# Edge counts of a graph layer: whole 1280-wide one-hots turned afterwards, against 320-wide ones that give the turned counts at once

## The chip, the cores and the metric

The kernel runs on one core of one Trainium2 chip. The metric is the device time of one execution in microseconds. The median of three runs before the change is 847.5 us (846.54 to 847.93).

## What is computed

1250 nodes with 512 features, 20000 edges sorted by their target `dst`. A two-layer graph convolution is followed by a mixture of eight experts. Only the graph part bears on the change:

```python
h = x @ W                                  # x is layer-normed, 1250 x 512
deg = segment_sum(ones, col, n)            # edges into each node, with one self-loop each
dis = where(deg > 0, rsqrt(deg), 0.0)
msg = h[row] * (dis[row] * dis[col])[:, None]
out = segment_sum(msg, col, n) + b         # twice, with relu between
# then: x = x + out; layernorm; router, top 2 of 8 experts, fc1, silu gate, fc2, weighted sum
```

The kernel writes the two segment sums as products with one matrix of counts, CT[source, target] = number of edges from source to target, plus one on the diagonal. CT is made once, from one-hots of the edge numbers, and used twice.

## The kernel before

Nodes lie in NT = 10 tiles of P = 128, NP = 1280 places with the padding. Edges lie in ET = 159 groups of 128, one edge to a partition, in EG = 3 groups to a turn of a loop (GE = 53). All engines run in one block of hand-ordered queues that wait on semaphores; a second block with the experts starts when every engine has left the first.

Stage 1, until about 57 us. VectorE splits `dst` into a tile number (`blk_f`) and a place in the tile (`dst_f`), makes `flags` (L689), one line per tile that says which edges lie in it, then runs the layer norm of ten tiles (`stats` L701, `rsqrt`, `xn` L751). Between the tiles it makes `hot_d` (L707) in seven parts: for every group a 128 x 128 one-hot of the target. TensorE turns xn (L383) and multiplies it by W1 (L400); ScalarE copies the result to `h`. `ranges()` finds, for each tile, the first and last turn with edges in it.

Stage 2, the count loop. For each of the ten target tiles VectorE masks the sources (`src_m`, L767), loads two bounds into registers (L769, L770), and loops (L771) over the turns; for each of three groups in a turn it writes a 1280-wide one-hot of the source (`hot_s`, L775). TensorE loads the same bounds (L425, L426), opens the sums with the diagonal (L435), and in its own loop (L439) does three 512, 512 and 256 wide bf16 products with `hot_d` as stationary operand (L446) and a one-wide one with `flags` for the degree (L449). After a tile ScalarE copies the counts to `Cs` (L623), TensorE transposes them by 128 x 128 pieces (`ct_block`, L420), ScalarE copies them twice (L611, L613) and GpSimd forms the rest `CTlo` (L352).

Stage 3. The last tile's counts are turned, `dis` is made from the degrees, ScalarE and VectorE form `hhi` (L631) and `hlo` (L801), and TensorE reads the flag `many_i`, branches (L374) and starts the first aggregation (`aggregate1`, L486).

Later: h1 @ W2 (L506), the second aggregation (L521) with residual and layer norm on VectorE and a store of each normed tile to `expert_inputs` (L291), then the load of six weight chunks (`raw`, L294), the routing on VectorE, the stores of the residual (L300), and the experts (L1148).

Of the kernel before, what the change touches and what calls it, by code (L numbers as in the profile page):

```python
# [15 lines left out]
F32 = mybir.dt.float32  # L16
# [16 lines left out]
EG = 3  # L33
GE = -(-EDGES // (EG * P))
ET = EG * GE
# [5 lines left out]
PARTS_AT = (1, 3, 4, 6, 7, 8, 9)  # L41
# [9 lines left out]
def build(nc, x, src, dst, W1, b1, W2, b2, rw, rb, wall, fc1b, fc2b, out):  # L51
    rows_dram = nc.dram_tensor("expert_inputs", (N + P, D), F32).ap()

    with ExitStack() as ctx:
# [21 lines left out]
        rows_stored = sem("rows_stored")  # L76
# [7 lines left out]
def graph_block(nc, outer, env):  # L84
# [7 lines left out]
    with ExitStack() as ctx:  # L92
# [7 lines left out]
        with (nc.sbuf_tensor("hot_d", [P, ET, P], BF16) as hot_d,  # L100
              nc.sbuf_tensor("flags", [P, NT * ET], BF16) as flags):
            pass
        with (nc.sbuf_tensor("hhi", [P, NT, D], F32R) as hhi,
              nc.sbuf_tensor("hlo", [P, NT, D], F32R) as hlo,
              nc.sbuf_tensor("dis_bc", [P, NP], F32) as dis_bc):
            pass
        sb("raw_place", [P, CH, CW], F32)


        with nc.sbuf_tensor("CTx", [P, NT, NP], F32) as CTx:  # L110
            pass
        CT = sb("CT", [P, NT, NP], F32R)
        CTlo = sb("CTlo", [P, NT, NP], FP8)


        with (nc.sbuf_tensor("cwT", [3 * EX, NT, P], F32R) as cwT,
              nc.sbuf_tensor("fc2b_sb", [3 * EX, D], F32) as fc2b_sb,
              nc.sbuf_tensor("fc2b_hi", [3 * EX, D], F32R) as fc2b_hi,
              nc.sbuf_tensor("fc2b_lo", [3 * EX, D], F32) as fc2b_lo,
              nc.sbuf_tensor("fc2b_3", [3 * EX, D], F32R) as fc2b_3):  # L120
            pass
        with nc.sbuf_tensor("h1hi", [P, KD, NP], F32R) as h1hi:
            pass
        h = sb("h", [P, NT, D], F32)
        with (nc.sbuf_tensor("hot_s", [P, EG, NP], BF16) as hot_s,
              nc.sbuf_tensor("eyez", [P, 2 * NP], BF16) as eyez,
              nc.sbuf_tensor("iota", [P, NP], FP16) as iota,
              nc.sbuf_tensor("src_i", [P, ET], I32) as src_i,
              nc.sbuf_tensor("dst_i", [P, ET], I32) as dst_i):
            pass  # L130
        with nc.sbuf_tensor("ranges_row", [1, 2 * NP], F32) as spare:
            pass
        with nc.sbuf_tensor("h1lo", [P, KD, NP], F32R) as h1lo:
            pass
        h1T = sb("h1T", [P, KD, NP], F32)
        xn1 = h1T[:, :, :].rearrange("p a b -> p (a b)").rearrange("p (t d) -> p t d", t=NT)
# [16 lines left out]
        with nc.sbuf_tensor("Wlo", [P, KD, D], F32R) as Wlo:  # L153
            pass
        Wg = sb("Wg", [P, KD, D], F32)
        with nc.sbuf_tensor("Whi", [P, KD, D], F32R) as Whi:
            pass
        Cs = sb("Cs", [P, NP], F32)
        xn = sb("xn", [P, 2, D], F32)
        xnT = sb("xnT", [P, 2, KD, P], F32)  # L160
        diag = xnT[:, :, :, :].rearrange("p a k n -> p (a k) n")
        b2_bc = sb("b2_bc", [P, D], F32)
        src_f = sb("src_f", [P, ET], F32)
        dst_f = sb("dst_f", [P, ET], FP16)
        blk_f = sb("blk_f", [P, ET], F32)
        src_m = sb("src_m", [P, ET], F32)
# [10 lines left out]
        deg = sb("deg", [P, NT], F32)  # L177
# [18 lines left out]
        rng_i = sb("rng_i", [1, 2, NT], I32)  # L196
# [9 lines left out]
        pool_made = sem("pool_made")  # L206
        flags_made = sem("flags_made")
        flags_summed = sem("flags_summed")
        ranges_made = sem("ranges_made")
        dve = sem("dve")  # L210
        var_made = sem("var_made")
        root_made = sem("root_made")
# [150 lines left out]
        def _(pe):  # L363
# [22 lines left out]
            for t in range(NT + 1):  # L386
                if t < NT:
                    pe.wait_ge(xn_made, t + 1)
                    if t >= 2:
                        pe.wait_ge(xnT_made, t - 1)  # L390
# [962 lines left out]
```

## Time and profile before

| | |
|---|---|
| time, median of 3 | 847.5 us |
| profiled execution | 847.87 us, its span 846.1 us |
| granted TensorE clock, mean | 0.958 |
| busy share of PE / PEld / DVE / ACT / POOL | 92% / 69% / 62% / 31% / 15% |
| first count product to last | 57.45 to 197.2 us |
| first product of the first aggregation | 211.3 us |
| experts start | 385.8 us |

PE is TensorE's products, PEld its weight loads, DVE VectorE, ACT ScalarE, POOL GpSimd. A q behind an engine is its sequencer, the part that reads instructions, computes registers and branches. The page's slices show PE at 9 tenths or more in nearly all of the span, with dips at the start, at about 200 us and from 340 to 420 us. All times in the rows are from the start of the span.

### The profile page before, as it was taken

The page shows a single profiled execution, that of the slowest core. Times are in us where ns is not written, and L with a number is a line of the kernel's source. Part 1 is how long each engine was busy: PE and PEld are TensorE (multiplying, and loading weights), DVE is VectorE, ACT ScalarE, POOL GpSimd, SP SyncE. Part 2 cuts the span into 40 slices and gives each one's busy share as a digit, 9 for nine tenths or more (in the row PEclk, how much of TensorE's full clock was granted, in tenths as well). Part 3 has the DMA queues.
Part 4 walks back from the last instruction along what each step waited for, and adds up shares of the span by engine and source line. Part 5 has one row for each costly group of instructions (what it writes and reads, how often), then busy time and mean ns, then how long its engine had stood idle before and what let it go on. Part 6 is the DMA issues. An engine that isn't in the chain of part 4 may idle for free.

```text
span 846.1 us, 11820 instructions
## 1 busy us (share of the span) xinstructions
PE 778.8 (92%) x3813; PEld 580.5 (69%) x3813; DVE 525.8 (62%) x877; ACT 265.4 (31%) x377; POOL 129.7 (15%) x107
## 2 busy tenths in 40 slices
PE   4999989884999999667899999999999999999994
PEld 2445544442888888555788788878788888788883
DVE  7989888885433466579633664745767767336332
ACT  1310123246433111204422444424455444223211
POOL 3000022243000000002111121211112221112111
PEclk9999999997999999757899999999999999999998
DMA  6010000000000001449024618348558492151211
GB/s 217 1 50 0 0 1 1 1 0 2 1 1 1 4 38 51 176 200 359 17 37 161 236 26 303 107 102 307 194 204 284 151 347 38 26 174 38 31 31 25
DMA packets 20583, 83.41 MB, mean 99 GB/s; under 512 B 3074, under 2 KB 3330, under 8 KB 13376
## 3 DMA queue, kind: packets, MB, share of 16 engines
q1 hardware_dynamic: 14832, 69.52, 21.6%
q0 software_dynamic: 5712, 13.37, 8.5%
q8 instruction: 24, 0.39, 0.2%
q14 instruction: 15, 0.12, 0.1%
HBM read 70.69 MB, written 12.20 MB: 98 GB/s over the span
## 4 chain that ended last, share of the span: by engine, by line
PE 51%; DVE 2%; issue 0%; ACT 0%; POOL 0%; DVEq 0%; POOLq 0%; ACTq 0%
PE ps L1148 47%; PE ps L1128 4%; DVE wlo_a L1246 1%; POOL out L1087 0%; DVE a L1261 0%; ACT ysb L1193 0%; DVE xlo L1236 0%; ACT t L1208 0%; DVE t L1252 0%; ACT xhi L1197 0%; DVEq L1046 0%; DVEq L1045 0%; DVEq L1259 0%; DVEq L1251 0%; DVEq L1256 0%
## 5 line engine op out<-in xcount | busy, mean ns | idle before, releaser
L775 DVE TENSOR_SCALAR hot_s<-iota,src_m 128x1280 bf16<-128x1280 f16 x186 | 118.3, 658 | 19.8 <-PE ps L449 14.6
L446 PE MATMUL ps<-hot_s,hot_d 128*128 128x512 bf16 x558 | 111.5, 343 | 10.2 <-DVE hot_s L775 10.1
L1148 PE MATMUL ps<-whi,xlo 128*128 128x512 f32 x384 | 108.8, 405 | 0.0
L1148 PE MATMUL ps<-whi,xhi 128*128 128x512 f32 x384 | 106.2, 398 | 0.7 <-ACT xhi L1197 0.7
L1148 PEld LDWEIGHTS ps<-whi,xhi 128*128 128x128 f32 x384 | 72.5, 189 | 18.6 <-ACT xhi L1197 1.1
L1210 ACT ACTIVATE ahi<-ps 128x512 fp32r<-128x512 f32 x48 | 28.7, 598 | 178.2 <-PE ps L1128 178.2
L1148 PEld LDWEIGHTS ps<-whi,xlo 128*128 128x128 f32 x384 | 71.5, 191 | 15.6
L1246 DVE TENSOR_TENSOR wlo_a<-raw,whi 128x2048 fp32r<-128x2048 f32 x33 | 74.4, 2288 | 9.3 <-ACT whi L1202 9.3
L1252 DVE TENSOR_TENSOR t<-ps,bias 128x512 f32<-128x512 f32 x48 | 33.1, 690 | 63.9 <-PE ps L1148 63.8
L1148 PE MATMUL ps<-wlo_a,xhi 128*128 128x512 f32 x256 | 71.4, 401 | 0.0
L1094 POOL DMA_INDIRECT xg<-expert_inputs,next_i x25 | 26.9, 1075 | 289.1 <-DVE next_i L1241 289.1
L1087 POOL DMA_INDIRECT out<-ysb,row_i x25 | 56.9, 2278 | 78.4 <-ACT ysb L1193 78.4
L446 PEld LDWEIGHTS ps<-hot_s,hot_d 128*128 x558 | 40.3, 97 | 41.0 <-issue 14.6
L1265 DVE TENSOR_TENSOR alo<-ps,ahi 128x512 fp32r<-128x512 f32 x48 | 33.2, 691 | 55.4 <-ACT ahi L1210 55.4
L352 POOL TENSOR_TENSOR CTlo<-xn,CT 128x512 fp8e4<-128x512 f32 (+1 forms) x30 | 35.8, 1220 | 162.1 <-ACT CT L613 162.1
L1148 PE MATMUL ps<-whi,alo 128*128 128x512 f32 x192 | 58.4, 405 | 0.0
L1148 PEld LDWEIGHTS ps<-wlo_a,xhi 128*128 128x128 f32 x256 | 49.2, 192 | 12.1
L1202 ACT ACTIVATE whi<-raw 128x2048 fp32r<-128x2048 f32 x31 | 56.9, 1905 | 0.0
L1148 PE MATMUL ps<-whi,ahi 128*128 128x512 f32 x192 | 55.3, 410 | 0.0
L1257 DVE TENSOR_TENSOR a<-ps,bias 128x512 f32<-128x512 f32 x48 | 33.1, 689 | 33.6 <-PE ps L1148 33.6
L1208 ACT ACTIVATE t<-t 128x512 f32<-128x512 f32 x48 | 30.1, 628 | 54.0 <-DVE t L1252 54.0
L1148 PE MATMUL ps<-wlo_a,ahi 128*128 128x512 f32 x152 | 41.6, 395 | 0.0
(214 smaller groups left out, 1147.6 us busy)
## 6 DMA issues: line engine op xcount, KB each, us to landing
raw<-in_wall SPq DMA_DIRECT2D x33, 1024.0 KB, 6.0
raw_b<-in_wall SPq DMA_DIRECT2D x15, 1024.0 KB, 6.0
bias<-in_fc1b SPq DMA_DIRECT2D x8, 1024.0 KB, 8.5
xres<-in_x SPq DMA_DIRECT2D x3, 768.0 KB, 6.1
expert_inputs<-h1T SPq DMA_DIRECT2D x9, 256.0 KB
out<-xres SPq DMA_DIRECT2D x9, 256.0 KB
Wg<-in_W SPq DMA_DIRECT2D x2, 1024.0 KB, 8.1
xg<-expert_inputs,next_i POOLq DMA_INDIRECT x26, 3.4
```

The costliest lines, as they stand in the source:

```text
L352: pool.tensor_tensor(CTlo[:, 4 * q:4 * q + m, b * P:(b + 1) * P], xn[:, n % 2, 0:m * P].rearrange("p (k n) -> p k n", k=m), CT[:, 4 * q:4 ...
L446: pe.matmul(o[:, lo:hi], to_tile, source[:, lo:hi], start=False, stop=False, skip_group_check=True)
L775: v.tensor_scalar(hot_s[:, j, :], iota[:, :], src_m[:, bass.ds(EG * i + j, 1)], None, ALU.is_equal)\
L1087: pool.indirect_dma_start(out, bass.IndirectOffsetOnAxis(row_i[:, :], 0), ysb[:, :], None, compute_op=ALU.add).then_inc(y_added, 16)
L1128: tr = pe.transpose(to[:, k * P:(k + 1) * P], of[:, k * P:(k + 1) * P], ident[:, :])
L1148: mm = pe.matmul(o, l[:, k, :], w(e, c)[:, k, :], start=start and n == 0, stop=stop and n == len(steps) - 1)
L1202: act.activation(chunk(upper(e, c)), loaded(e, c), ACT.Copy).then_inc(hi_act, 1)
L1208: act.activation(t1[:, q, :], t1[:, q, :], ACT.Silu).then_inc(sl_made, 1)
L1246: v.tensor_tensor(chunk(lower(e, c)), loaded(e, c), chunk(upper(e, c)), ALU.subtract)\
L1252: v.tensor_tensor(t1[:, q, :], bank(2 * q), bias[:, e % 2, q, 0, :], ALU.add)\
L1257: v.tensor_tensor(a[:, q, :], bank(2 * q + 1), bias[:, e % 2, q, 1, :], ALU.add)\
L1265: v.tensor_tensor(alo[:, q, :, :].rearrange("p k n -> p (k n)"), bank(4 + q), ahi[:, q, :, :].rearrange("p k n -> p (k n)"), ALU.subtract)\
```

## The change

The matrix of counts is made turned, CT[source, target], and in NB = 40 blocks of B = 32 targets instead of 10 tiles of 128:

- The source number is split: its low seven bits (`slo_f`) pick one of 128 places, its tile number goes into a `key` together with the target: key = HOTW * block + 32 * source tile + (dst mod 32), HOTW = 320.
- `stat_s` (128 places x 157 groups, edge group innermost) is the stationary one-hot of the source's place. It is made on VectorE by one `tensor_scalar` per place, 128 of them with 157 elements each, in five parts. `hot_dlo` (32) and `hot_blk` (40) are made in the same way; 157 products of these two give the degrees ahead of the loop.
- In the loop VectorE writes one 320-wide one-hot per group (`hot`, eight slots) and TensorE does one product 320 wide with `stat_s[:, :, i]`, a stationary operand with a step of 157 elements. A turn of the loop is one group. Bounds are loaded eight at a time, one call for four blocks.
- ScalarE copies the block's 320 sums from PSUM straight into CT (or into `CTx`, when a count is large). `Cs`, `ct_block`, `CTlo` and GpSimd's part go.
- Since the degrees are known early, `hhi` and `hlo` of seven node tiles are made before the loop (PE_EARLY = 7) and the x @ W1 of the other three lies inside it, a quarter per block.
- Buffers are laid out by hand in one `arena`. The six weight chunks are loaded before the stores of the normed rows, not after them, and `xn1` has four slots with a wait for the store of the tile four before.

The sorted edges give 196 pairs of a group and a block with edges in it (the sum over the 40 blocks, 26, 11, 9, 8, 7 and so on down to 3 and 1), against 186 groups in 62 turns before.

```diff
-EG = 3
-GE = -(-EDGES // (EG * P))
-ET = EG * GE
+ET = -(-EDGES // P)
+B = 32
+NB = NP // B
+HOTW = NT * B
+HOTS = 8
+DVE_PARTS = 5
+PE_EARLY = 7
...
+        def block_bounds(engine, b):
+            _, v = nc.values_load_multi_w_load_instructions(
+                rng_i[0:1, b:b + 4, :].rearrange("p b q -> p (b q)"), engines=[engine], min_val=0, max_val=ET,
+                bass_reorder=False,
...
             sp.wait_ge(h_ps, 2 * NT)
             for i in range(3):
                 sp.dma_start(fc2b_sb[i * EX:(i + 1) * EX, :], fc2b).then_inc(fc2b_in, 16)
+            for c in range(CH):
+                sp.dma_start(raw[:, c, :], wall[c, :, :]).then_inc(raw_in[c], 16)
...
-            sp.wait_ge(agg2_ps, NT)
-            for c in range(CH):
-                sp.dma_start(raw[:, c, :], wall[c, :, :]).then_inc(raw_in[c], 16)
...
+            def degrees(a, b):
+                pe.wait_ge(deg_hot_made, 1)
+                for i in range(a, b):
+                    mm = pe.matmul(bank(0)[0:B, 0:NB], hot_dlo[:, :, i], hot_blk[:, :, i],
+                                   start=(i == 0), stop=(i == ET - 1))
...
             n_hot = pe.alloc_register("pe_hot")
             pe.reg_mov(n_hot, 0)
+            at_hot = pe.alloc_register("pe_slot")
             pe.wait_ge(ranges_made, 1)
-            pe.wait_ge(hot_d_made, len(PARTS_AT))
-            pe.sem_inc(hot_free, EG)
...
+            pe.wait_ge(many_found, 1)
+            pe.wait_ge(stat_dve, DVE_PARTS)
+            pe.wait_ge(hhi_made, PE_EARLY - 1)
+            pe.wait_ge(hlo_made, PE_EARLY - 1)
+            pe.wait_ge(pool_made, 18)
+            pe.sem_inc(hot_free, HOTS)
+
+            for b in range(NB):
+                if b % 4 == 0:
+                    bounds = block_bounds(mybir.EngineType.PE, b)
+                first, last = bounds[b % 4]
+                o = bank(b % 4)
+                if b >= 4:
+                    pe.wait_ge(ct_made, b - 3)
+                t, r = b // PER, b % PER
+
+                pe.matmul(o[:, t * B:(t + 1) * B], eye_b[:, :], eye_b[:, r * B:(r + 1) * B],
+                          start=True, stop=False, skip_group_check=True)
                 with pe.Fori(first, last) as i:
...
+                    pe.reg_add(n_hot, n_hot, 1)
+                    pe.reg_alu(at_hot, n_hot, HOTS - 1, op=ALU.bitwise_and)
+                    s = nc.s_assert_within(pe.snap(at_hot), 0, HOTS - 1,
+                                           skip_runtime_bounds_check_because="masked to its low bits")
+                    pe.wait_ge(hot_made, n_hot)
+                    pe.matmul(o[:, 0:HOTW], stat_s[:, :, bass.ds(i, 1)].rearrange("p n a -> p (n a)"),
+                              hot[:, bass.ds(s, 1), :].rearrange("p a n -> p (a n)"),
+                              start=False, stop=False, skip_group_check=True).then_inc(hot_free, 1)
+                pe.matmul(o[:, 0:1], eye_b[:, :], zero_b[:, :], start=False, stop=True,
                           skip_group_check=True).then_inc(counts_ps, 1)
...
+                late = PE_EARLY + b // KD
+                if late < NT:
+                    mm = h_quarter(late, b % KD)
+                    if b % KD == KD - 1:
+                        mm.then_inc(h_ps, 1)
+                    if b % KD == 1 and late + 2 < NT:
+                        turn_x(late + 2)
...
+            def one_hot(out, of, a, b):
+
+                for c in range(a, b):
+                    f = v.tensor_scalar(out[:, c, :], of[:, :], float(c), None, ALU.is_equal)
+                return f
...
+                with v.Fori(first, last) as i:
+                    v.reg_add(n_hot, n_hot, 1)
+                    v.reg_alu(at_hot, n_hot, HOTS - 1, op=ALU.bitwise_and)
+                    s = nc.s_assert_within(v.snap(at_hot), 0, HOTS - 1,
+                                           skip_runtime_bounds_check_because="masked to its low bits")
+                    v.wait_ge(hot_free, n_hot)
+
+                    v.tensor_scalar(hot[:, bass.ds(s, 1), :].rearrange("p a n -> p (a n)"), iota[:, :],
+                                    key[:, bass.ds(i, 1)], float(-HOTW * b), ALU.subtract, ALU.is_equal)\
+                     .then_inc(hot_made, 1)
+                late = PE_EARLY + (b - KD) // KD
+                if b >= KD and b % KD == 1 and late < NT:
+                    lower_h(late)
```

## Rows read from the trace of the kernel before

**Rows 1.** The page: the span, and busy time, share and instructions of TensorE.

```profile
span 846.1 us, 11820 instructions
PE 778.8 (92%) x3813; PEld 580.5 (69%) x3813; DVE 525.8 (62%) x877; ACT 265.4 (31%) x377; POOL 129.7 (15%) x107
```

**Rows 2.** Stretch: us; busy PE, PEld, DVE, ACT, POOL; clock, DMA share, GB/s.

```profile
100.00:197.00 97.00, 86.55 (x574) 46.44 (x573) 81.48 (x123) 31.35 (x64) 29.45 (x24) 1.00 0.00 1
202.00:211.00 9.00, 2.75 (x11) 1.94 (x11) 5.05 (x14) 7.48 (x16) 3.44 (x4) 0.50 0.01 3
```

**Rows 3.** Timeline of TensorE: loop's first and last products, first of the aggregation.

```profile
57.45 0.70 PE L435 MATMUL ps<-eyez 128*128 128x512 bf16 x3
...
197.17 0.16 PE L451 MATMUL ps<-eyez 128*128 128x1 bf16 x1
...
211.28 4.58 PE L486 MATMUL ps<-CT,hhi 128*128 128x512 f32 x10 [5.84 <-ACT hhi L631]
215.69 2.43 PE L486 MATMUL ps<-CT,hlo 128*128 128x512 f32 x10
```

**Rows 4.** TensorE's loop, its sequencer: ns min/median/max, first and last start us.

```profile
L439 PEldq ALU_OP  x62: 32/32/32, 58.7 to 196.6; - x62
L439 PEldq COMPARE_BRANCH  x62: 76/212/250, 58.8 to 196.7; - x62
...
L439 PEldq COMPARE_BRANCH  x1: 213/213/213, 60.9 to 60.9; - x1
L439 PEldq FUSED_REGOPS  x1: 41/41/41, 61.2 to 61.2; - x1
...
L446 PEldq FUSED_REGOPS  x1: 55/55/55, 61.3 to 61.3; - x1
...
L449 PEldq FUSED_REGOPS  x1: 42/42/42, 61.4 to 61.4; - x1
```

**Rows 5.** One turn of VectorE's loop, the same columns; then three 1280-wide one-hots.

```profile
L771 DVEq COMPARE_BRANCH  x1: 62/62/62, 88.8 to 88.8; - x1
L771 DVEq FUSED_REGOPS  x1: 51/51/51, 89.0 to 89.0; - x1
...
56.93 1.48 DVE L775 TENSOR_SCALAR hot_s<-iota,src_m 128x1280 bf16<-128x1280 f16 x3 [1.89 <-issue]
```

**Rows 6.** TensorE's loads of the loop bounds, one value each, by line.

```profile
L425 PEldq TENSOR_LOAD <-rng_i x10: 298/302/495, 54.8 to 186.3; - x10
```

**Rows 7.** The branch ahead of the aggregation, and a PSUM copy of 256 columns.

```profile
L374 PEldq COMPARE_BRANCH  x2: 3703/3705/3707, 207.5 to 285.9; - x2
...
200.46 0.38 ACT L611 ACTIVATE xn<-ps 128x256 f32<-128x256 f32 x1 [0.52 <-POOL CTlo L352]
```

**Rows 8.** Products of TensorE ahead of the loop, and ten small pairs of the routing.

```profile
25.63 3.60 PE L400 MATMUL ps<-Wg,xnT 128*128 128x512 f32 x8
...
359.17 0.41 PE L547 MATMUL ps<-mem_b,ones_b 128*128 128x8 bf16 x10
```

**Rows 9.** By line: weight loads of the count products, mean ns of one.

```profile
L446 PEld LDWEIGHTS ps<-hot_s,hot_d 128*128 x558 | 40.3, 97 | 41.0 <-issue 14.6
```

**Rows 10.** VectorE's one-hots, limits and `hlo`: by line, by source line, and timeline.

```profile
L707 DVE TENSOR_TENSOR hot_d<-iota,dst_f 128x2944 bf16<-128x2944 f16 (+1 forms) x7 | 22.3, 3181 | 0.0
...
L720 DVE TENSOR_REDUCE ranges_row<-ps 1x530 f32<-1x1590 f32 x1 | 1.8, 1794 | 0.0
L727 DVE SCALAR_TENSOR_TENSOR ranges_row<-ranges_row 1x530 f32<-1x530 f32 x2 | 1.4, 695 | 0.0
...
L689 DVE TENSOR_SCALAR flags<-blk_f x10: 174/252/1279, 4.8 to 7.2; 128x159 bf16<-128x159 f32 x10
...
207.49 6.93 DVE L801 SCALAR_TENSOR_TENSOR hlo<-h,dis,hhi 128x512 fp32r<-128x512 f32 x10 [1.87 <-ACT hhi L631]
```

**Rows 11.** Timeline after the second aggregation: residual stores, the first expert.

```profile
371.83 13.47 SPq L300 DMA_DIRECT2D out<-xres  x10
...
385.83 1.94 PE L1128 MATMUL ps<-ident,xg 128*128 128x128 f32 x8 [1.97 <-PEq L92]
```

More of the change, by code:

```diff
@@ L75, in build @@
         raw_in = [sem(f"raw_in{c}") for c in range(CH)]
[L76 removed]
+        rows_stored = [sem(f"rows_stored{i}") for i in range(4)]
         next_set = sem("next_set")
@@ L97, in sem @@
             return ctx.enter_context(nc.semaphore(name))
[L100 to L111, printed above, removed]
@@ L259, in graph_block, with all_rows_stored @@
         flat = ps[:, :, :].rearrange("p b n -> p (b n)")
+        def block_bounds(engine, b):
+            _, v = nc.values_load_multi_w_load_instructions(
+                rng_i[0:1, b:b + 4, :].rearrange("p b q -> p (b q)"), engines=[engine], min_val=0, max_val=ET,
+                bass_reorder=False,
+                skip_runtime_bounds_check_because="the bounds are held to 0 .. ET where they are made")
+            return [(nc.s_assert_within(v[2 * q], 0, ET - 1, skip_runtime_bounds_check_because="under the end"),
+                     v[2 * q + 1]) for q in range(4)]
+        def all_rows_stored(eng):
+            for i in range(4):
+                eng.wait_ge(rows_stored[i], 16 * len(range(i, NT, 4)))
         block = ctx.enter_context(nc.Block())
@@ L464, in spread_dis @@
+            large = pe.value_load(many_i[0:1, 0:1], min_val=0, max_val=1)
             def spread_dis():
@@ L632, in _ @@
+            with act.If(large != 0):
+                counts_out(CTx)
+            with act.Else():
+                counts_out(CT)
             act.wait_ge(disbc_ps, NT)
@@ new lines, in _ @@
+            stats_of(0, 1)
+            v.wait_ge(root_made, 1)
+            norm(0)
+            normed(0)
+            normed(1)
+            v.wait_ge(pool_made, 1)
+            degree_places()
+            normed(2)
+            groups_used()
+            stats_of(1, 2)
+            v.wait_ge(root_made, 2)
+            norm(1)
+            normed(3)
+            limits()
+            v.wait_ge(deg_ps, 1)
+            v.tensor_copy(degs[:, :], bank(0)[0:B, 0:NB]).then_inc(degs_made, 1)
+            normed(4)
@@ L798, in _ @@
-            v.wait_ge(h_made, NT)
-            for t in range(NT):
-                v.wait_ge(hhi_made, t + 1)
-                v.scalar_tensor_tensor(hlo[:, t, :], h[:, t, :], dis[:, t:t + 1], hhi[:, t, :],
-                                       ALU.mult, ALU.subtract).then_inc(hlo_made, 1)
+            at_hot = v.alloc_register("v_slot")
+            for b in range(NB):
+                if b % 4 == 0:
+                    bounds = block_bounds(mybir.EngineType.DVE, b)
+                first, last = bounds[b % 4]
+                with v.Fori(first, last) as i:
+                    v.reg_add(n_hot, n_hot, 1)
[9 more added lines that the diff above has]
+                    lower_h(late)
```

588 lines of the change are left out of this document (315 added, 273 removed).

## The prediction, made before the changed kernel ran

> **What bounds the kernel now.** I read the page first: TensorE is busy for 92% of the span [rows 1], so the graph part and the experts both hang on what TensorE does or waits for. The stretch view then cuts out the count loop: from 100 to 197 us TensorE is busy 86.6 of 97 us and VectorE 81.5 of 97, at the full granted clock of 1.00 (2.4 GHz) [rows 2]. It is a stage in which both engines are nearly full with real work. The timeline gives its ends: first product at 57.45, last at 197.17, first aggregation product at 211.28 [rows 3]. So stage 1 is 57.5 us, the loop 139.7 us, and the turn to the aggregation 14.1 us. These three are what the change rewrites; I carry them as one date, the start of the aggregation, 211.3 us.
>
> The point that decides lies below the busy rows. A loop whose body holds one product needs a turn of the sequencer for every product, and a sequencer's registers and branches aren't counted as busy. So I read the sequencer rows of both loops [rows 4, 5].
>
> **The loop, turns.** On TensorE a taken branch lasts 0.212 us. In one turn the branch starts at 60.9, the register work at the loop's top at 61.2 and the one that holds the wait for the one-hot at 61.3 [rows 4]. The durations of an all-sequencer turn are 0.212 + 0.041 + 0.055 + 0.032 = 0.34 us; between one such instruction and the next lie some 0.06 us (61.2 plus 0.041 to 61.3, and so on), with the weight load and the product sent in one of the gaps. Four gaps make 0.25, so a turn with one product can't be under 0.59 us. Before, three groups shared a turn and each had 0.53 us of real product work, so this was hidden. The change adds four register operations per turn (the mask and its copy, and the address of a second operand that moves, a product and a sum); the step from 0.042 for the smaller group of operations to 0.055 for the larger [rows 4] prices one at 0.013, so 0.05 in all. I take 0.65 us with a little for the rest. VectorE's turn is shorter: branch at 88.8, top at 89.0 [rows 5], about 0.5, with the additions 0.56; its one-hot of 320 is a quarter of one that starts every 0.465 us (three in 1.48, the last 0.55 long) [rows 5], so 0.2 to 0.3. Nothing of the engines' work binds, TensorE's sequencer does: 196 turns x 0.65 = 127.4 us, against 139.7 for the whole loop before.
>
> **The loop, blocks.** Forty starts and ends instead of ten. Each has the leaving branch, the diagonal product, the closing one, and the loop's setup: about 0.3 over a turn, less 0.14 because the last branch isn't taken (0.076 against 0.212) [rows 4]; I take 0.2, x 40 = 8 us. Each fourth block loads eight bounds. A load of one value takes 0.302 [rows 6], and the bounds check behind it is now switched off. No row shows a load of eight: from below it is one such load, 0.36 with its gap, from above eight, 2.9 us. I take 1.2, nearer to one, because the words are adjacent and asked for in one call: x 10 = 12 us (3.6 to 29). The copies to CT are 320 columns from PSUM, near the 0.38 for 256 [rows 7], on ScalarE with four banks in rotation: hidden. A tile of x @ W1 is eight products in 3.60 us [rows 8], so each of the twelve quarters in the loop is 0.9; a block of five turns is 3.4 us of sequencer with 0.7 of products, so they are covered; were they not, 11 us. The loop is 127 + 8 + 12 = 147.4 us.
>
> **The stationary operand with a step.** In the loop each weight load reads 128 elements 314 bytes apart. Contiguous it lasts 97 ns [rows 9], and no row has a stepped one. Below 0.5 us it is hidden under the turn of 0.65. If each element cost what eight adjacent ones do, it would be 8 x 0.097 = 0.78 and with a product of 0.13 not hidden behind it the pace would be 0.9. That is a rival below.
> The Trainium skill, SBUF — State Buffer (the note on cachelines under the port mapping), says that consecutive reads within one 16-byte line run at full rate and each read that crosses to a new line pays; by that rule every element of this operand pays, and it speaks against "edge groups innermost". How much it pays no row here shows.
>
> **Stage 1.** VectorE sets its end now and after. Removed up to 57.45: `hot_d` 22.3 in seven parts, `flags` 2.7 (4.8 to 7.2 and the last one's own length), the reduction over them 1.8, `ranges()` 3.8 (two steps of 0.695, two much like them, six small) [rows 10], and the 1.9 in which VectorE was idle and loaded its bounds [rows 5]: 32.5. Added: 200 one-hots of 157. Ten of `flags`, 159 wide from f32, go from 4.8 to 7.2 with one of 1.28 among them [rows 10], so the others start every 0.16 or so; a 16-bit source should halve the 0.08 that the elements take, so 0.12 (bounds 0.11 and 0.16; at one element a cycle 0.24): 24.0 us. New splits 0.9, some twenty small operations for blocks in use and limits 4.2, `dis` and the test for large counts 2.1, seven `hlo` that used to come after the loop at 0.69 (ten in 6.93) [rows 10] 4.9. And VectorE now waits in order for the degrees: TensorE has three tiles of xn and x @ W1 at some 4.3 each (3.60 and the turns) [rows 8] and 157 small pairs. Ten such pairs took 0.41 [rows 8], so 0.04 each from below; 0.10 if the weight load isn't hidden; at 0.06 they make 9.4 and VectorE waits some 6 us (0 to 15). Sum 42.1, so stage 1 ends at 57.5 - 32.5 + 42.1 = 67 us. TensorE, with seven tiles instead of ten, is through about 9 us before that, so it is not what ends stage 1.
>
> **The turn to the aggregation.** Gone from the path are the transposes of the last tiles, `dis`, and the first `hhi`. What is left: the last copy, 0.5 with its signals, and then the branch of L374, which took 3.70 us just ahead of the first product [rows 7] and is started only when all counts are in. The timeline blames `hhi` for the 5.84 us before the first product [rows 3], but the branch started at 207.5 and so ran to 211.2 [rows 7]. Nothing in the change takes it away, so 4.7 instead of 14.1 us.
>
> **After that.** From 202 to 211 us the clock is granted at 0.50 (1.2 GHz) with TensorE busy 2.75 of 9 us [rows 2], and the first ten products take 4.58 where the next take 2.43 [rows 3]. The changed kernel too reaches the aggregation after a gap, and out of a loop with far less product time; I count no difference. Should the clock fall within the loop, 0.13 becomes 0.27 and stays under the turn. The six weight chunks go out ahead of the second aggregation instead of behind it, but the experts start at 385.83 behind the residual stores that end at 385.3 [rows 11], so an earlier arrival is worth 0. The normed rows' stores queue behind 6 MB on SP; xn1's wait is for a store four tiles (over 20 us) before: 0.
>
> **Sum.** 67.0 + 147.4 + 4.7 = 219.1 against 211.3: plus 7.8. The profiled execution is 847.87 (span 846.1 and 1.8 around it), 0.4 over the median: 847.9 + 7.8 = 855.7, so 856 us. Stage 1 loses 9.5, the loop 7.7, the turn to the aggregation gives back 9.4. About 0.2% (1.7 us) is what a measurement can tell from no change.
>
> **Rivals.** A: the registers are cheaper than charged. Place: TensorE's turn and its loads of bounds. If the four added operations cost nothing beyond the floor of 0.59 and a load of eight costs one round trip, 196 x 0.06 + 8.4 = 20 us fall away: 836 us, faster. It decides at 7.8 + 1.7 us saved: at my bounds, a turn of 0.60. For it: groups of operations are fused in the rows; against: each larger group is longer. 0.25.
> B: the weight load with a step binds, pace 0.9: 196 x 0.25 = 49 us, 905 us. From a load of 0.52 on it counts. 0.12.
> C: loads one by one at 2.9 and register operations not fused (0.09 each for two): 17 + 35 = 52, each alone half as much, 872 to 908 us. 0.15.
> D: the 157-wide one-hots don't reach the fast rate: 200 x 0.12 = 24 us, 880 us. 0.07.
> E: the turns aren't paid because the sequencers run ahead, and the loop goes at the engines' 0.35: 147.4 - 59, 797 us. Against it: the sequencer's instructions come in order and each turn needs a branch. This is the case in which the change does what its smaller products suggest; seen from it, my forecast says the change doesn't. 0.04.
> F: branches are cheaper than read. At half the taken branch's 0.212 the pace is 0.55, 20 us less, 836 us. 0.03.
> The Trainium skill, Advanced Engine Details and Errata (Control Flow Timing), has a compare-and-branch at about 108 ns; by that figure F would hold on TensorE, but the row says 0.212, and the row decides.
>
> **Chances.** My forecast, 848 to 864 us, 0.34. Faster by over 0.2%: A, E and F, 0.32, less 0.02 of A that ends close to zero, 0.30. Within: these 0.02 and 0.04 of the forecast's lower edge, 0.06. Slower: its other 0.30 with B, C and D, 0.64. Range 834 to 900 us: it takes in A, C alone and D, and leaves out E and the far end of B and C.
>
> **What would show it.** Right: the products of the loop about 0.65 us apart with TensorE busy under half of the stage, VectorE's one-hots starting at the same pace, the loop from 67 to 214 us, and 3.7 us of branch ahead of the aggregation. Wrong: a pace under 0.59 (E, F), weight loads over 0.5 us (B), TENSOR_LOAD rows of over 2 us per four blocks or extra sequencer rows in a turn (C), one-hots over 0.2 us apart (D), or a change after the aggregation starts, which I put at none.

## The result, and the profile after

The changed kernel takes 890.0 us (887.6 to 890.9 in four runs) where the kernel before takes 847.7: the ratio is 1.050, 95% interval 1.047 to 1.052. The profiled execution has a span of 889.1 where it was 846.1, so 43.0 us are to be found. The forecast was 856.

The page of the changed kernel, the lines that answer to [rows 1]:

```profile
span 889.1 us, 12142 instructions
PE 767.3 (86%) x3372; PEld 561.1 (63%) x3372; DVE 459.9 (52%) x1073; ACT 238.3 (27%) x327; POOL 92.3 (10%) x84
```

Every engine has less work than before, TensorE by 11.5 us and VectorE by 65.9, and the kernel is slower. The time is in stretches in which every engine has gaps. The timeline of TensorE in the changed kernel, at the places that [rows 3] and [rows 11] show for the kernel before:

```profile
82.72 0.48 PE L513 MATMUL ps<-hot,stat_s 128*128 x1 [0.35 <-issue]
...
250.94 0.48 PE L513 MATMUL ps<-hot,stat_s 128*128 x1 [0.28 <-issue]
...
255.35 4.11 PE L548 MATMUL ps<-CT,hhi 128*128 128x512 f32 x10 [3.92 <-issue]
259.29 2.44 PE L548 MATMUL ps<-CT,hlo 128*128 128x512 f32 x10
...
428.89 1.94 PE L1261 MATMUL ps<-ident,xg 128*128 128x128 f32 x8 [1.97 <-PEq L96]
```

The aggregation starts at 255.4 instead of 211.3, 44.1 later, and the first expert at 428.9 instead of 385.8, 43.1 later. So all of the loss has happened by the start of the aggregation, and what lies behind it moved by 1 us. The stretch from 82 to 251 us and parts of it (columns as in [rows 2]):

```profile
82.00:251.00 169.00, 109.67 (x303) 41.01 (x303) 61.02 (x200) 19.37 (x43) 0.00 (x0) 0.55 0.02 7
...
82.00:107.00 25.00, 14.36 (x30) 4.54 (x31) 8.74 (x30) 0.44 (x1) 0.00 (x0) 0.50 0.00 0
107.00:168.00 61.00, 46.73 (x122) 17.95 (x121) 24.41 (x79) 6.56 (x14) 0.00 (x0) 0.62 0.00 0
```

VectorE is busy for 36% of the loop, TensorE for 65%, and that at a granted clock of 0.55. The loop before had both at 84 to 89% at a clock of 1.00 [rows 2]. One whole turn of TensorE's loop, 190.6 to 191.3 us, its sequencer by line (columns as in [rows 4]), with the product's weight load:

```profile
L507 PEldq FUSED_REGOPS  x1: 41/41/41, 190.7 to 190.7; - x1
L507 PEldq ALU_OP  x1: 36/36/36, 191.1 to 191.1; - x1
L507 PEldq COMPARE_BRANCH  x1: 208/208/208, 191.2 to 191.2; - x1
...
L509 PEldq ALU_OP  x1: 36/36/36, 190.8 to 190.8; - x1
...
L510 PEldq MOVE  x1: 37/37/37, 190.8 to 190.8; - x1
...
L513 PEldq FUSED_REGOPS  x1: 64/64/64, 190.9 to 190.9; - x1
L513 PEld LDWEIGHTS ps<-hot,stat_s x1: 140/140/140, 191.1 to 191.1; 128*128 x1
```

The order in time is: the loop's top (190.65), the AND of L509 (190.75), the copy of L510 (190.85), the address and the wait of L513 (190.94), weight load and product (191.06), the index's step (191.09), the branch (191.19), the next top (191.45). That is 0.80 us for one product. The AND and the copy stand in the stream as instructions of their own, at 0.10 us each. Sorted by the forecast's terms:

| up to | forecast | measured | missed by |
| --- | --- | --- | --- |
| end of stage 1 | 67.0 | 82.2 | +15.2 |
| loop | 147.4 | 169.2 | +21.8 |
| turn to the aggregation | 4.7 | 3.9 | -0.8 |

The loop's 169.2 are 196 turns of 0.81 (158.8), ten loads of eight bounds, and 2 us in block 0, where VectorE is slower than TensorE (below); the rest is under 2. The loads:

```profile
L287 PEldq TENSOR_LOAD <-rng_i x10: 588/592/792, 81.3 to 241.6; - x10
```

### The profile page after: what moved, and what is told of

Read it like the earlier page. It is cut to its first block, busy times and chain, and to the rows that moved or that the text cites. A ratio compares the mean times of both kernels' runs of the same rounds, so it can differ in the third digit from the quotient of the medians.

```text
span 889.1 us, 12142 instructions
## 1 busy us (share of the span) xinstructions
PE 767.3 (86%) x3372; PEld 561.1 (63%) x3372; DVE 459.9 (52%) x1073; ACT 238.3 (27%) x327; POOL 92.3 (10%) x84
## 4 chain that ended last, share of the span: by engine, by line
PE 49%; DVE 2%; issue 0%; ACT 0%; POOL 0%; DVEq 0%; POOLq 0%; ACTq 0%
PE ps L1281 45%; PE ps L1261 4%; DVE wlo_a L1379 1%; POOL out L1220 0%; DVE a L1394 0%; ACT ysb L1326 0%; DVE xlo L1369 0%; ACT t L1341 0%; DVE t L1385 0%; ACT xhi L1330 0%; DVEq L1179 0%; DVEq L1178 0%; DVEq L1392 0%; DVEq L1384 0%; POOLq L1251 0%
## 5 line engine op out<-in xcount | busy, mean ns | idle before, releaser
L513 PE MATMUL ps<-hot,stat_s 128*128 x196 | 87.2, 465 | 56.5 <-issue 29.0
L922 DVE TENSOR_SCALAR hot<-iota,key 128x320 f16 x196 | 59.3, 303 | 102.4 <-PE ps L513 74.9
L513 PEld LDWEIGHTS ps<-hot,stat_s 128*128 x196 | 27.4, 144 | 113.8 <-issue 113.0
L427 PE MATMUL ps<-Wg,xnT 128*128 128x512 f32 x80 | 57.1, 855 | 7.7 <-ACT xnT L654 3.4
L691 ACT ACTIVATE CT<-ps 128x320 fp32r<-128x320 f32 x40 | 17.5, 437 | 144.5 <-PE ps L516 144.5
```

Of the source, the lines that this page charges most:

```text
L427: return pe.matmul(bank(H_BANKS[t]), xnT[:, t % 2, k, :], Wg[:, k, :], start=(k == 0), stop=(k == KD - 1))
L513: pe.matmul(o[:, 0:HOTW], stat_s[:, :, bass.ds(i, 1)].rearrange("p n a -> p (n a)"), hot[:, bass.ds(s, 1), :].rearrange("p a n -> p (a n)" ...
L922: v.tensor_scalar(hot[:, bass.ds(s, 1), :].rearrange("p a n -> p (a n)"), iota[:, :], key[:, bass.ds(i, 1)], float(-HOTW * b), ALU.subtrac ...
```

## Experiments on the loop

Three readings were set against each other. S: the pace is that of TensorE's instruction stream, and each register operation that isn't fused costs a slot of it. E: the product sets it, at the half clock. V: VectorE's one-hots set it. Unless it says otherwise a number is the start of the first aggregation product, 255.4 in the changed kernel; the stage before the loop ends between 80.1 and 83.0 in them, and where that matters the loop's own length to the first aggregation product stands beside it (173.2 in the changed kernel).

**More register work on TensorE.**

```diff
+                    pe.reg_alu(more, n_hot, HOTS - 1, op=ALU.bitwise_and)
```

> One more register operation (a second AND into a register that nobody reads) in every turn of TensorE's counting loop. Theory S (the loop goes at the pace of TensorE's instruction stream, in which each register operation that is not fused takes 0.095 us): the 170 turns in which TensorE did not wait for VectorE go from 0.80 to 0.90, so the aggregation starts some 16 us later, at 271, and the span is 905; block 0, where VectorE's turn of 0.90 sets the pace, stays as it is. Theory E (the product itself, 0.47 on average at the half clock, sets the pace): 0. Theory V (VectorE's one-hots set the pace): 0.

It took 889.1 us, no change. But the trace shows only one ALU_OP between the loop's top and the copy: the result was read by nobody, so the operation was dropped when the program was compiled. The run tells nothing of the price, only that the instructions in the trace have to be looked at before a zero is believed. It tells something else. With the same instructions as the changed kernel its loop up to the aggregation is 2.1 us shorter, 171.1 from the opening product at 82.56 to 253.64: steady turns take 0.79 and 0.83 in place of 0.80 and 0.84.

```profile
247.64 0.48 PE L515 MATMUL ps<-hot,stat_s 128*128 x1 [0.31 <-issue]
248.43 0.48 PE L515 MATMUL ps<-hot,stat_s 128*128 x1 [0.30 <-issue]
```

So the loop has two paces for the same instructions, some 0.013 us a turn apart; what chooses between them stays open. A loop that is 2 us shorter, at turns of 0.79 and 0.83, needs no edit to explain it. Each experiment was run once, the last version five times. The next run uses the result of its operation.

```diff
-                    pe.reg_alu(at_hot, n_hot, HOTS - 1, op=ALU.bitwise_and)
+                    pe.reg_alu(more, n_hot, 1023, op=ALU.bitwise_and)
+                    pe.reg_alu(at_hot, more, HOTS - 1, op=ALU.bitwise_and)
```

> As pe_op, but with an operation that is used: the turn's number goes through an AND with 1023 and then through the AND with 7, so both must run. Theory S (each unfused register operation of TensorE's turn takes 0.095): turns from 0.80 to 0.90 where VectorE does not set the pace, 0.095 x 170 = 16 us; block 0 unchanged at 0.90; the aggregation starts at 271, span 905. Theory E (the product sets the pace): 0. A third possibility, F: the two ANDs are fused into one instruction, then less than 5 us.

```profile
L510 PEldq ALU_OP  x196: 36/36/39, 81.6 to 266.3; - x196
...
L511 PEldq ALU_OP  x196: 32/32/32, 81.7 to 266.4; - x196
...
271.52 3.77 PE L550 MATMUL ps<-CT,hhi 128*128 128x512 f32 x9 [4.33 <-issue]
```

Both ANDs run, 0.1 us apart, and the aggregation starts at 271.5, 16.2 later, although the loop starts 0.9 earlier; the time is 907.0. An instruction of 32 ns costs the kernel 17 us in its 196 turns. That is S, within a microsecond or two; E and V had 0.

**The same on VectorE.** The edit is the same in VectorE's loop alone.

> The same doubled AND, in VectorE's turn alone. Theory S: VectorE's own turn goes from 0.67 to 0.76, still under TensorE's 0.80, and so costs nothing in blocks 1 to 39; in block 0, where its turn is 0.90, it costs 0.09 x 26 = 2 us: the aggregation starts at 257 to 258. Theory V (VectorE's loop sets the pace): 0.09 x 196 = 17 us.

```profile
255.15 2.08 PE L548 MATMUL ps<-CT,hhi 128*128 128x512 f32 x4 [4.40 <-issue]
```

The aggregation starts at 255.2 and the time is 890.3. The loop to the aggregation is 175.1, 1.9 more: 1.5 in block 0, and 0.5 between the last product and the aggregation. The stage before it happened to end 2.1 earlier. V, which had 17, is out.

**A register operation less.**

```diff
-                    s = nc.s_assert_within(pe.snap(at_hot), 0, HOTS - 1,
+                    s = nc.s_assert_within(pe.snap(at_hot, donate=True), 0, HOTS - 1,
```

and the same on VectorE.

> The slot's register is handed to the product and to the one-hot as it is, without the copy (the MOVE goes in both engines' loops; nothing else changes and the counts stay right). Theory S: TensorE's turn 0.80 - 0.095 = 0.71, VectorE's 0.67 - 0.08 = 0.59: 16 us less in blocks 1 to 39 and 2 less in block 0: the aggregation starts at 237 to 239, span 871 to 873. Theory E: 0. If each MOVE runs beside something else: less than 5.

```profile
235.81 4.64 PE L548 MATMUL ps<-CT,hhi 128*128 128x512 f32 x10 [4.16 <-issue]
```

871.1 us: 19 us less for one MOVE of 36 to 37 ns in each engine's loop, with the same products at the same half clock (their median is 480 ns, against 481). It is a microsecond or two more than S forecast, of which 1.0 is in the stage before.

**A product of half the width.**

```diff
-                    pe.matmul(o[:, 0:HOTW], stat_s[:, :, bass.ds(i, 1)].rearrange("p n a -> p (n a)"),
-                              hot[:, bass.ds(s, 1), :].rearrange("p a n -> p (a n)"),
+                    pe.matmul(o[:, 0:HOTW // 2], stat_s[:, :, bass.ds(i, 1)].rearrange("p n a -> p (n a)"),
+                              hot[:, bass.ds(s, 1), :].rearrange("p a n -> p (a n)")[:, 0:HOTW // 2],
```

> The product of each turn covers 160 of the 320 places (the counts of the source blocks 5 to 9 are left out; two short products ahead of the loops give the unused columns a value). One-hots, registers and loops stay. Theory S: the turn stays at 0.80 and the aggregation starts at 255 as in the changed kernel, within 2 us; only the mean length of a product falls, from 0.47 to about 0.3. Theory E: the pace falls with the product, by 0.15 to 0.2 a turn, some 25 to 35 us. Theory V: 0.

The line of the product, in the changed kernel and here (the last two numbers of the first part are busy us and mean ns):

```profile
L513 PE MATMUL ps<-hot,stat_s 128*128 x196 | 87.2, 465 | 56.5 <-issue 29.0 <-DVE hot L922 26.9
```

```profile
L516 PE MATMUL ps<-hot,stat_s 128*128 x196 | 63.4, 345 | 72.4 <-DVE hot L925 46.5 <-issue 25.9
```

```profile
253.05 4.21 PE L551 MATMUL ps<-CT,hhi 128*128 128x512 f32 x9 [4.29 <-issue]
```

Taking 24 us of products away added 16 us of idle time, and E, which had 25 to 35 us less, is out. The loop to the aggregation is 171.3, 1.9 less, but that isn't the product's: from block 9 on the turns are 0.79 and 0.83 as in pe_op, which has the full product and a loop of 171.1.

**TensorE without AND and copy.**

```diff
-                    pe.reg_alu(at_hot, n_hot, HOTS - 1, op=ALU.bitwise_and)
-                    s = nc.s_assert_within(pe.snap(at_hot), 0, HOTS - 1,
-                                           skip_runtime_bounds_check_because="masked to its low bits")
...
-                              hot[:, bass.ds(s, 1), :].rearrange("p a n -> p (a n)"),
+                              stat_s[:, :, :].rearrange("p n a -> p (n a)")[:, 0:HOTW],
```

> TensorE's turn loses the AND and the copy that make the slot's number; its product reads one fixed stretch of 320 columns of stat_s in place of the one-hot, so the counts are wrong and everything that follows works on other values; only the loop is to be read. Semaphores and VectorE's loop stay as they are. Theory S: TensorE alone would need 0.80 - 0.19 = 0.61, so VectorE's turn of 0.67 takes over: 0.13 x 170 = 22 us less, the aggregation starts at 233. Theory E: 0, or less than 3. Theory V: 0.

```profile
205.72 0.48 PE L510 MATMUL ps<-stat_s 128*128 128x320 bf16 x1 [0.18 <-DVE hot L919]
206.38 0.48 PE L510 MATMUL ps<-stat_s 128*128 128x320 bf16 x1 [0.17 <-DVE hot L919]
...
230.30 4.63 PE L545 MATMUL ps<-CT,hhi 128*128 128x512 f32 x10 [4.20 <-issue]
```

The aggregation starts at 230.3, 25 us earlier, where S had 22. In most blocks from 12 on the products follow each other every 0.67 us, VectorE's turn: with 0.19 off TensorE's turn, the next stream in line sets the pace, as forecast.

**Fewer turns.** First two groups in a turn, everything else as it was.

```diff
-                with pe.Fori(first, last) as i:
+                with pe.Fori(first, last, PER_TURN) as i:
...
+                    for j in range(PER_TURN):
+                        mm = pe.matmul(o[:, 0:HOTW], stat_s[:, :, bass.ds(i + j, 1)].rearrange("p n a -> p (n a)"),
+                                       hot[:, bass.ds(s * PER_TURN + j, 1), :].rearrange("p a n -> p (a n)"),
+                                       start=False, stop=False, skip_group_check=True)
```

> Two groups in a turn, with the slot's number still made by AND and copy: 109 turns, 218 products. Theory S: TensorE's turn is 0.80 + 0.22 to 0.27 for the second product, 1.02 to 1.07, VectorE's 0.67 + 0.22 = 0.89 to 1.0: 109 x 1.05 = 114, 8 for the blocks and 4 to the first aggregation product: it starts at 82 + 126 = 208, span 842. Theory E (0.47 a product): 218 x 0.47 = 102, the quarters of x@W1, 22, and the blocks: the same within 6 us, so this run measures the price of a turn and does not tell S from E.

847.0 us, the time of the kernel before; the aggregation starts at 211.6 against 211.3, and 3.6 later than S had it. At 191 us a turn of two takes 1.05 us, as forecast: 0.28 from product to product and 0.77 to the next turn. In block 0, where VectorE is slow, it takes 1.14.

Then four groups in a turn, with fixed slots and a pair of semaphores for each slot.

```diff
-ET = -(-EDGES // P)
+PER_TURN = 4
+ET = -(-EDGES // P) + PER_TURN - 1
...
-            pe.sem_inc(hot_free, HOTS)
+            for j in range(PER_TURN):
+                pe.sem_inc(hot_free[j], 1)
...
+                    for j in range(PER_TURN):
+                        pe.wait_ge(hot_made[j], n_hot)
+                        pe.matmul(o[:, 0:HOTW], stat_s[:, :, bass.ds(i + j, 1)].rearrange("p n a -> p (n a)"), hot[:, j, :],
+                                  start=False, stop=False, skip_group_check=True).then_inc(hot_free[j], 1)
...
+                    for j in range(PER_TURN):
+                        v.wait_ge(hot_free[j], n_hot)
+                        v.tensor_scalar(hot[:, j, :], iota[:, :], key[:, bass.ds(i + j, 1)], float(-HOTW * b),
+                                        ALU.subtract, ALU.is_equal).then_inc(hot_made[j], 1)
```

> Four groups in a turn on both engines, with four fixed slots and a pair of semaphores for each, so no AND and no copy; three padding groups behind the last so that a turn may run over its block (such groups hold no place of the block and add zeros). 196 turns become 60 with 240 products. Theory S: what is paid per turn falls to under a third, and VectorE's four one-hots take over: 0.51 + 3 x 0.35 = 1.57 a turn, 94 us, and some 10 to 12 for the 40 blocks: the loop takes about 105 in place of 169, the aggregation starts near 189, the span is near 825. Theory E (0.47 to 0.48 a product): 240 x 0.48 = 115 and the x@W1 quarters, 22, on top, and the blocks, so near 150: span 870. Theory V (0.67 to 0.90 for each one-hot whatever the loop): 240 x 0.67 = 161, no gain: 885 to 900.

Stretch view of its loop, the product's line, and the first aggregation product:

```profile
83.00:163.00 80.00, 70.34 (x347) 42.56 (x347) 58.38 (x241) 19.53 (x43) 0.00 (x0) 0.92 0.04 14
```

```profile
L514 PE MATMUL ps<-hot,stat_s 128*128 128x320 bf16 x240 | 55.8, 354 | 6.8 <-DVE hot L919 3.1 <-issue 1.4
```

```profile
167.38 4.15 PE L548 MATMUL ps<-CT,hhi 128*128 128x512 f32 x10 [4.04 <-issue]
```

803.0 us, 5% under the kernel before. The loop to the aggregation falls from 173.2 to 84.4, with 44 products more in it. It beat S's own forecast by 22 us, because VectorE's one-hots, 0.30 us long, start every 0.21 to 0.22 when neither AND nor copy stands between them, where 0.35 had been assumed. TensorE's granted clock is 0.92 in this loop, and its products take 354 ns on average in place of 465. TensorE is busy for 70 of 80 us, but that doesn't make it the bound: four products that had queued up start 0.13 to 0.17 apart at 92.9 us, while at 91.0, where they take the one-hots as they come, they start 0.15 to 0.21 apart. What bounds this loop was not tried.

**The place of the code.** In block 0 VectorE's turn is 0.90 us, in the other blocks 0.67, with the same instructions.

```diff
-                with v.Fori(first, last) as i:
+                at_head = dict(head_slot={mybir.EngineType.DVE: 0}) if b == 0 else {}
+                with nc.Fori(first, last, engines=v_only, **at_head) as i:
```

> VectorE's loop of block 0 is placed at the start of a stretch of its instruction stream; all else is as in the changed kernel. It looks at why VectorE's turn is 0.90 in block 0 and 0.67 in all others. Theory L (the place of the loop's code): block 0 goes at 0.67 on VectorE, and TensorE's 0.80 to 0.84 sets the pace: 0.07 x 20 = 1.5 to 2 us less up to the aggregation, which starts at 253.5. Rival (something that is only true early in the run, as the stream that is still loading, or TensorE's own turns): 0.90 as before, 0.

VectorE's one-hots from 95 us on, in the changed kernel and then with the loop moved:

```profile
95.39 0.30 DVE L922 TENSOR_SCALAR hot<-iota,key 128x320 f16 x1 [0.60 <-issue]
96.30 0.30 DVE L922 TENSOR_SCALAR hot<-iota,key 128x320 f16 x1 [0.60 <-issue]
97.20 0.30 DVE L922 TENSOR_SCALAR hot<-iota,key 128x320 f16 x1 [0.60 <-issue]
```

```profile
95.11 0.30 DVE L924 TENSOR_SCALAR hot<-iota,key 128x320 f16 x1 [0.37 <-issue]
95.78 0.30 DVE L924 TENSOR_SCALAR hot<-iota,key 128x320 f16 x1 [0.37 <-issue]
```

TensorE's first product with a one-hot, the loop moved:

```profile
83.44 0.48 PE L513 MATMUL ps<-hot,stat_s 128*128 x1 [1.71 <-DVE hot L924]
```

From 0.90 to 0.67 by the place of the same code. Little of it reaches the time: block 0 takes 22.3 us in place of 23.1. TensorE's turns there are 0.79, but VectorE's first one-hot comes at 82.98, a microsecond later than before, and TensorE waits 1.7 for it. The aggregation starts at 252.2, 3.2 earlier; 0.6 of that is the stage before, 0.8 is block 0, and the rest is the loop's other pace, 0.79 and 0.83 a turn, that pe_op has too. TensorE has slower places of its own: turns of up to 0.97 in block 8 and 0.92 in block 26, and they stayed so here, where its code did not move. In no_copy, whose turn has one instruction less, the later of them is in block 29, at 0.80 against 0.70 to 0.74. That fits a matter of place; no run moved TensorE's loop alone. The Trainium skill, Advanced Engine Details and Errata (ISA Cache), says that the instruction cache works in lines of 256 instructions; a loop that lies across a line's edge would fit, but the run shows only that the place decides.

## Experiments on the turn to the aggregation and on stage 1

```diff
-                with pe.If(large != 0):
-                    products(CTx, lambda part: part.bitcast(F32))
-                with pe.Else():
-                    products(CT, lambda part: part)
+                products(CT, lambda part: part)
```

> TensorE's choice between the two forms of the aggregation products is taken away at both places and only the fast form is left (the form for nodes with very many edges is left out, which these inputs do not need). Forecast's reading (the branch of 3.7 lies on the path just ahead of the first aggregation, and under queued products ahead of the second): 3.7 to 4 us less between the last count copy and the first product, nothing at the second: the span is 885. Rival (another wait stands behind it, such as the last copy of the counts): under 1.

```profile
248.37 4.45 PE L545 MATMUL ps<-CT,hhi 128*128 128x512 f32 x10 [0.57 <-ACT CT L688]
```

882.8 us. The idle time ahead of the first product falls from 3.92 to 0.57, and from the start of the loop's last product to it there are 1.1 us in place of 4.4: 3.3 for this branch. The other 3.6 us up to this product are 1.6 in stage 1 and 2.0 in the loop, whose turns are 0.79 and 0.83 here, the pace that pe_op has too. Up to the first expert nothing more is gained (0.1), so the second branch was hidden.

**Stage 1.** VectorE's timeline in the changed kernel shows its long waits:

```profile
33.12 0.18 DVE L769 RECIPROCAL rs<-sd 128x3 f32<-128x3 f32 x1 [7.34 <-ACT sd L648]
...
38.88 0.32 DVE L842 TENSOR_REDUCE lim<-ps 80x1 f32<-80x157 f32 x1 [4.20 <-PE ps L457]
44.67 0.19 DVE L869 COPY degs<-ps 32x40 f32<-32x40 f32 x1 [5.48 <-PE ps L438]
...
46.82 0.17 DVE L872 TENSOR_SCALAR t<-ps 128x10 f32<-128x10 f32 x1 [1.51 <-PE ps L466]
...
55.22 0.19 DVE L847 TENSOR_SCALAR lim_row<-ps 1x40 f32<-1x40 f32 x1 [3.62 <-PE ps L472]
...
57.69 0.18 DVE L769 RECIPROCAL rs<-sd 128x3 f32<-128x3 f32 x1 [1.66 <-ACT sd L648]
```

That is 23.8 us of waiting where 6 had been forecast. The first test fills it:

```diff
             stats_of(1, 2)
+            source_places(0)
+            source_places(1)
             v.wait_ge(root_made, 2)
...
+            source_places(2)
             limits()
             v.wait_ge(deg_ps, 1)
```

> VectorE's order in stage 1: the first two parts of the source one-hots are made before it waits for the second root (idle 7.3 there), the third before it takes the limits and waits for the degrees (idle 4.2 and 5.5); nothing else moves. Theory W (the stage ends late because VectorE waits some 24 us in an in-order chain, and its work could fill that): 7.3 us certainly and 3.5 of the 9.7 behind: stage 1 ends at 71 to 72 in place of 82, and all that follows is 9 to 11 earlier: span near 879. Rival (VectorE's order is not what ends the stage; TensorE's half-clock x@W1 tiles and the degrees come late all the same and the one-hots only push the waits back): under 3 us.

```profile
78.77 0.18 PE L505 MATMUL ps<-eye_b 128*128 128x32 bf16 x1 [3.66 <-DVE hlo L815]
```

The stage ends at 78.8, 3.4 earlier, and the time is 888.4: nearer to the rival, which had under 3, than to W's 10. VectorE now has free time behind the degrees and waits there, 3.9 us for a root of ScalarE's and 1.4 for TensorE. So most of its waits are an effect. TensorE is busy for 53.7 of the 61.5 us from 14 to 75.5 in the changed kernel, its longest wait 2.7. From its timeline:

```profile
21.82 3.70 PE L427 MATMUL ps<-Wg,xnT 128*128 128x512 f32 x8 [0.69 <-ACT xnT L654]
25.45 5.79 PE L438 MATMUL ps<-hot_blk,hot_dlo 128*32 128x40 bf16 x78
31.17 1.11 PE L409 MATMUL ps<-ident,xn 128*128 128x128 f32 x4
32.97 5.60 PE L427 MATMUL ps<-Wg,xnT 128*128 128x512 f32 x8 [0.69 <-ACT xnT L654]
...
38.77 5.87 PE L438 MATMUL ps<-hot_blk,hot_dlo 128*32 128x40 bf16 x79
...
48.52 6.36 PE L427 MATMUL ps<-Wg,xnT 128*128 128x512 f32 x8 [0.69 <-ACT xnT L654]
```

The first x@W1 tile behind each run of narrow degree products takes 5.6 and 6.4 us instead of 3.7; from 30 to 45 us the granted clock is 0.73. The second test takes the narrow products away:

```diff
-                for i in range(a, b):
+                for i in range(a, b, 16):
```

> Of the 157 narrow degree products of stage 1 only every sixteenth is left (10), so the degrees are wrong and all that follows works on other values; only stage 1 is to be read. In the changed kernel TensorE goes through stage 1 almost without a gap, from 14 to 75.5, with 11.7 us of degree products and 34.8 us for seven tiles of x@W1 that take 25.6 at the full clock. Theory C (TensorE's chain ends the stage, and the clock falls after the narrow degree products): 10.9 us of products go and most of the 9.3 that the half clock costs: TensorE is through at 55 to 58, VectorE's own work (57 us busy) then ends the stage at 62 to 67 in place of 82. Rival R (the clock falls there whatever the degree products do): TensorE is through at 64 to 65, the stage ends at 70 to 72. Rival O (only VectorE's order counts): as fill showed, at most 3 us less.

```profile
26.66 3.70 PE L427 MATMUL ps<-Wg,xnT 128*128 128x512 f32 x8 [0.69 <-ACT xnT L654]
30.20 0.27 PE L456 MATMUL ps<-ident,used 128*80 128x128 f32 x1
...
33.71 3.70 PE L427 MATMUL ps<-Wg,xnT 128*128 128x512 f32 x8 [0.69 <-ACT xnT L654]
...
57.05 1.04 PE L409 MATMUL ps<-ident,xn 128*128 128x128 f32 x8
64.71 0.19 PE L505 MATMUL ps<-eye_b 128*128 128x32 bf16 x1 [6.62 <-DVE hlo L815]
```

The stage ends at 64.7, 17.5 earlier. TensorE is through at 58.1 instead of 75.6, also 17.5 earlier: 10.6 us of degree products, and the two tiles behind them at 3.70, so 4.6 that the half clock had cost; the first tile, the small transposes and the sums make up most of the remaining 2.3. VectorE still ends 6.6 behind it, as before. VectorE's last stretch of work without a wait, 24 us long, starts at 40.2 instead of 57.7, again 17.5 earlier. Theory C holds in its dates: in this order TensorE's chain sets when VectorE's last stretch starts, and so the stage's end. VectorE's own work counts too: fill took some 9 us out of that stretch, and the end came 3.4 earlier before other waits took over. Of the 9.3 us of half clock, some 5 went with the degree products; the first and the fifth tile stay slow without them (5.90 and 5.37), each behind a wait of its own (1.5 and 2.7 us), which was not tried.

**The best version.** Four groups in a turn, and all five parts of the source one-hots in VectorE's waits.

> quads and, in stage 1, all five parts of the source one-hots in VectorE's waits: two ahead of the second root, one ahead of the limits, one ahead of the degrees, one ahead of the bounds. fill took 3.4 us off the stage with three parts moved and showed new waits behind them; with all five, VectorE has only its short steps left there, and TensorE's stage-1 work, which ended at 75.6, or the last root ends the stage: the loop starts at 75 to 77 in place of 82 to 83, 6 to 7 us below quads: 796, between 794 and 801. If the one-hots delay a step that TensorE waits for, there is no gain over quads: 803.

799.7 us in five runs (797.1 to 800.4), ratio to the kernel before 0.942 (0.940 to 0.945). The stage ends at 79.8 and the loop to the aggregation takes 84.8. It gained 3 us on quads, not 7: TensorE's last transposes of the stage end at 76.6 here, and the loop waits 3.3 us more for the last `hlo`, which VectorE can only make behind ScalarE's `hhi`.

## Why the prediction was right or wrong

The sign and the mechanism of the loop were right, its price and the account of stage 1 were not: 8 us forecast, 43 measured in the profiled execution. By the forecast's steps:

- **"TensorE's sequencer" binds the loop, not the engines' work: right.** pe_op_live, no_copy and narrow show it from three sides.
- **"Four register operations per turn … 0.05 in all": the step that failed.** The price of 0.013 each was read from instructions in which such operations are fused [rows 4], and carried over to the AND and the copy of the slot's number. Those two are not fused: each is an instruction with a slot of 0.10. (The second operand's address is fused and did cost little: 64 ns against 55.) A turn takes 0.80 where I took 0.65; with the mean of 0.81 the 196 turns make +31 us. The half of rival C on register operations, "0.09 each for two", had it; I gave C 0.15. That half of C alone would have made 856 + 35 = 891, within a microsecond of the 890.0 measured, but by luck: it keeps stage 1 15 us too early and the blocks and loads 13 us too dear.
- **"40 blocks x 0.2" and "1.2" for a load of eight: both too high.** Between two blocks the products are as far apart as within one, so the blocks cost nothing beyond their turns (-8), and a load of eight takes 0.59, 0.67 with its gap (-5). These two misses hid a part of the first one.
- **Stage 1 ends at 67: missed by 15.** The step is "VectorE waits some 6 us" together with "TensorE … is not what ends stage 1". The 9 us by which TensorE would be ahead were near the mark (6.6), but VectorE stands behind it in order, so its lead does not matter: in few_degrees both end 17.5 us earlier together. Two terms of it were too small: a pair of degree products takes 0.074 (5.79 for 78, 5.87 for 79), not 0.06, and x@W1 was charged at the full clock. Four of the seven tiles took 5.4 to 6.4 us in place of 3.7.
- **A fall of the clock "stays under the turn": right in the loop, but it was asked only there.** The products last 0.47 us there, so that the sign "TensorE busy under half of the stage" did not hold: it was 65%. Stage 1, where TensorE has the narrow products, was not looked at with that question.
- **VectorE's turn of "0.56": 0.67, and 0.90 in block 0.** It has the AND and the copy too, and its place in block 0 costs 2 us.
- **The stepped weight load, rival B: not binding.** It takes 142 ns in the median where the contiguous one before took 96 to 97 [rows 9] and the one of the closing product in the same loop takes 104. The Trainium skill's rule on cachelines (SBUF — State Buffer), which spoke against this layout, agrees in its sign. 45 ns more are small beside a turn of 0.80; no run had the contiguous layout. In quads, with a row of 160 elements instead of 157, it is 143.
- **One-hots of 157 at 0.12: right.** 32 of them in 3.64 us are 0.114 each, so rival D fell.
- **The branch ahead of the aggregation: right.** It took 3.3 here and no_branch gives 3.3 back.
- **The sequencer's branch at 0.212: right**, 208 here, so F fell; the 108 ns of the Trainium skill, Advanced Engine Details and Errata (Control Flow Timing), are not what these rows show on TensorE, where the step from branch to the loop's top is 0.27.
- **Nothing after the aggregation's start: right within 1 us.** From there to the first expert it is 173.5 us in place of 174.6, so the earlier weight chunks are worth 1 us at most.

## What to carry to other kernels

Before a loop is given smaller bodies, count the instructions that stand in its sequencer per turn, and price each by the distance between starts, not by its duration: here an operation of 32 to 37 ns cost 95 ns of every turn, and a turn of one product cost 0.8 us with 320 columns and with 160. Fixed slots with a semaphore each, and several groups in a turn with padding at the end, took the same work from 173 to 84 us. And where an engine seems ahead in a stage, ask who stands in order behind it: here 9 us of one engine's work put into its waits moved the end by 3.4 us only.

## What was not expected

- A register operation in the loop is fused or not by its form: the step of the turn's count and the addresses were fused, the AND and the copy weren't. A copy made only to fix a register's value, one on each engine, cost 19 us.
- The place of a loop's code decides between 0.67 and 0.90 us a turn on VectorE.
- In the denser loop of quads TensorE has its clock back: 0.92 in place of 0.55, with each product 354 ns on average instead of 465.
- One-hots 0.30 us long can start every 0.21.
- The same instructions can run at turns of 0.79 or of 0.80 us, which is 2 us in this loop.
